# A transformer block with routed experts: another order of its beginning, and of the scores of its last two groups

## Chip, cores and metric

One Trainium2 chip, one core. The metric is device time in microseconds of one execution. The engines are TensorE (matrix products into PSUM; the profile calls it PE, and PEld its loading of stationary operands), VectorE (DVE), ScalarE (ACT), GpSimd (POOL) and SyncE (SP), which here only issues DMAs. Each engine runs its own list of instructions in order and waits on semaphores.

## What is computed

Sizes: x is 4 x 512 x 256 in float32; 16 heads of 16; 8 experts, each 256 to 1024 to 256, with at most 320 tokens each.

```python
xn = layernorm(x)                                  # no scale, no shift
qkv = xn @ Wqkv.T + bqkv
attn = softmax(q @ k.T / 4) @ v                    # per batch of 512 tokens and head
attn = attn @ Wo.T + bo
logits = xn @ gate.T                               # 2048 x 8
e = argmax(logits);  p = softmax(logits)[e]
rank = how many earlier tokens chose the same e    # in order of tokens
slot = e * 320 + rank, if rank < 320               # else the token is dropped
y[slot] = gelu(xn[token] @ wi[e]) @ wo[e]
out = x + attn + p * y[slot]
```

## The kernel before

All products that need float32's precision are made of float32r parts: an operand is copied by ScalarE as its "high" part, VectorE (or GpSimd) subtracts it from the original for the "low" part, and a product is three matmuls, high x high, low x high and high x low (`product`, L1132 to L1134). So everything that TensorE multiplies in the front passes first a turn (transposition, L1127) into PSUM, then ScalarE's copy, then VectorE's subtraction.

The front works on four batches b of 512 tokens, each four tiles t of 128. For each batch: SP loads it; VectorE takes the statistics (`bn_stats`, `bn_aggr`, L848 and L851), adds the epsilon; ScalarE takes the root; VectorE the reciprocal and the normalised tokens `xn` (L859); TensorE turns them (`turn_tokens`); ScalarE makes `xT_h` (`tokens_high`, L675), VectorE `xT_l` (`tokens_low`, L890). Then TensorE makes the values and the gate's logits of each of the four tiles (`values`, 264 columns), and four query/key products of 512 columns per batch (`queries_keys`, 16 in all). ScalarE takes the values out to `vg` (`values_out`, L699); the query/key results go as high and low parts to DRAM (`parts_high`, `parts_low`, SP's store L399). Before any of it, the weights, loaded on ScalarE's queue, are turned and split too (`weights_high`, `weights_low` after the change; L681 and L886). `keep_warm` lets TensorE multiply ones while it waits.

Tokens are routed in two rounds r, batches 0 and 1, then 2 and 3. VectorE picks the expert of each token (`choose_experts`: five small instructions on `vg`, giving `onehb`); TensorE counts the chosen experts by tile (`count`); VectorE copies the counts (`tile_counts`, `countsb`, L925); TensorE makes the ranks (`rank`, L1182 and L1183); VectorE turns them into slots (`slots`, ending in `to_slot`, L942). Each round's `to_slot` raises `s_index` by one. GpSimd waits for 1 ahead of its first scatter of 128 rows and for 2 ahead of its ninth; sixteen scatters (L479) write `xn` to their slots in DRAM, which GpSimd filled with zeros earlier. SP stores eight query/key parts, waits for all scatters, and loads the rows of expert 0 (`load_rows`, `xd_even`), with which the experts start.

The orders of all engines are written out by hand. TensorE's order of the front, before:

```python
            values(0, range(2))
            turn_tokens(1)
            values(0, range(2, TB))
            values(1, range(TB))
            turn_tokens(2)
            queries_keys(0)
            queries_keys(1)
            count(0)
            turn_output_weights()
            values(2, range(2))
            rank(0)
            turn_tokens(3)
            values(2, range(2, TB))
            queries_keys(2)
            values(3, range(TB))
```

Attention then works on 16 groups g of four heads of one batch. A group has eight `scores` (two matmuls into two of six PSUM banks each, L1401), eight exponentials on ScalarE (`exponential`, L817) and four `weigh` (eight matmuls with the values, L1419; in the last group `weigh_last`, L1436). Ahead of them stand the row maxima of the group, two groups in advance (`max_scores`, L1287, reduced by VectorE, L1006): GpSimd splits them (`split_max`, L536 and L538), TensorE turns them (`turn_max`), ScalarE copies them to `mrow` (L757), and SP sends them in four transfers (`load_max`, L426) into a row of `stack`, so that the score product subtracts them. `MAXED` is 14: the last two groups have no maxima of later groups to make. TensorE runs `scores(g, 0)` of a group behind a wait for its maxima row.

## Time and profile before

| | us |
|---|---|
| median of 3 runs | 368.13 |
| lowest, highest | 366.86, 368.53 |
| profiled execution | 366.49 |
| its span, first to last instruction | 364.7 |
| busy in it: TensorE | 350.4 |
| VectorE | 274.2 |
| ScalarE | 251.1 |
| GpSimd | 201.0 |

The profile is of one execution, whose own time stands beside its span; starts are counted from the span's start. TensorE's granted clock is 1.000 as a mean of the span. Matmuls are pipelined, and their ends are modelled, so consecutive ones overlap in a timeline; the distance between two starts tells what one costs. An idle time in brackets is the engine's own, and the name behind the arrow is what ended it.

### The profile page before, as it was taken

The numbers are of one execution on the slowest core, as the hardware profiler recorded it, in microseconds if no ns is written. First come the engines' busy times: TensorE is split into PE (matmuls) and PEld (weight loads), VectorE is DVE, ScalarE is ACT, GpSimd is POOL, SyncE is SP. The second block draws the span as 40 slices with busy tenths as digits, with TensorE's granted clock in tenths as the row PEclk, the third lists the DMA queues.
The fourth block names the chain that finished last, engine by engine and source line by source line (L and its number), as shares of the span: only waits on it lengthen the run. The fifth ranks groups of instructions, "written<-read, shape, count | busy, mean of one in ns | idle before, by whom it ended". The sixth has DMA issues, their size and how long they took to land.

```text
span 364.7 us, 6698 instructions
## 1 busy us (share of the span) xinstructions
PE 350.4 (96%) x2515; PEld 237.4 (65%) x2515; DVE 274.2 (75%) x382; ACT 251.1 (69%) x344; POOL 201.0 (55%) x281
## 2 busy tenths in 40 slices
PE   7999998999999999999989999999999999999895
PEld 7879777999999989899953333443444344444233
DVE  3996664644738686856579999999999999999424
ACT  1656764765856556575746787887878978787890
POOL 3104747174383335443253467896888859868530
PEclk9999999999999999999999999999999999999999
DMA  7479978997877467752134233072622518010011
GB/s 244 136 281 322 343 250 281 393 323 259 230 228 210 151 202 197 246 143 79 39 92 129 59 95 84 10 168 61 152 84 70 126 42 212 24 53 11 1 61 58
DMA packets 37052, 56.03 MB, mean 154 GB/s; under 512 B 4238, under 2 KB 23964, under 8 KB 37020
## 3 DMA queue, kind: packets, MB, share of 16 engines
q1 hardware_dynamic: 28528, 34.54, 28.5%
q0 software_dynamic: 7264, 19.87, 20.3%
q10 hardware_dynamic: 1228, 1.19, 1.0%
q8 instruction: 20, 0.33, 0.4%
q14 instruction: 12, 0.10, 0.1%
HBM read 37.37 MB, written 17.83 MB: 151 GB/s over the span
## 4 chain that ended last, share of the span: by engine, by line
PE 81%; DVE 8%; ACT 3%; issue 2%; DMA 2%; POOL 2%; ACTq 0%; SPq 0%; DVEq 0%; POOLq 0%
PE ps L1132 15%; PE ps L1419 14%; PE ps L1134 13%; PE ps L1133 13%; PE ps L1287 10%; PE ps L1401 10%; PE ps L1127 4%; DVE negm L1006 3%; ACT probs L817 2%; DMA acc<-in_L_attn_hidden_states 2%; PE ps L1436 1%; DVE stats L848 1%; POOL acc L603 1%; DVE xT_l L890 1%; DMA xd_even<-slots_scratch 1%
## 5 line engine op out<-in xcount | busy, mean ns | idle before, releaser
L1006 DVE TENSOR_REDUCE negm<-ps 128x2 f32<-128x1024 f32 x128 | 150.0, 1212 | 11.4 <-PE ps L1287 9.9
L817 ACT ACTIVATE probs<-ps 128x1024 f32<-128x1024 f32 x128 | 127.2, 1023 | 30.8 <-PE ps L1401 29.4
L469 POOL TENSOR_TENSOR wo_l<-raw_wo,wo_h 128x1024 fp32r<-128x1024 f32 x16 | 38.4, 2406 | 64.5 <-ACT wo_h L695 64.5
L1419 PE MATMUL ps<-probs,vslot 128*32 128x512 f32 (+1 forms) x584 | 66.7, 528 | 0.3 <-ACT probs L817 0.3
L1287 PE MATMUL ps<-stack 48*128 48x512 f32 x256 | 56.9, 451 | 1.8 <-DVE negm L1006 1.3
L1401 PE MATMUL ps<-stack 50*128 50x512 f32 x256 | 58.2, 461 | 0.4 <-ACT probs L817 0.2
L1032 DVE TENSOR_TENSOR hidden<-g,hidden 128x640 fp32r<-128x640 f32 x28 | 29.4, 1052 | 38.1 <-ACT hidden L772 37.8
L1401 PEld LDWEIGHTS ps<-stack 50*128 50x128 f32 x256 | 23.3, 183 | 42.5 <-DVE negm L1006 20.8
L506 POOL DMA_DIRECT2D stack<-parts_scratch x96 | 48.9, 525 | 0.4 <-PE ps L1134 0.4
L1287 PEld LDWEIGHTS ps<-stack 48*128 48x128 f32 x256 | 23.5, 184 | 27.8 <-ACT probs L817 17.1
L1132 PE MATMUL ps<-xdT_h,wi_h 128*128 128x320 f32 x128 | 40.1, 314 | 0.8 <-DVE xdT_l L953 0.8
L1134 PE MATMUL ps<-xdT_l,wi_h 128*128 128x320 f32 x128 | 39.5, 308 | 0.0
L1133 PE MATMUL ps<-xdT_h,wi_l 128*128 128x320 f32 x128 | 39.5, 308 | 0.0
L1132 PE MATMUL ps<-hidden,wo_h 128*128 128x320 f32 x112 | 36.0, 322 | 0.0
L766 ACT ACTIVATE g<-ps 128x640 f32<-128x640 f32 x32 | 22.6, 706 | 17.7 <-PE ps L1134 17.3
L1134 PE MATMUL ps<-hidden,wo_h 128*128 128x320 f32 x112 | 34.6, 309 | 0.0
L1133 PE MATMUL ps<-hidden,wo_l 128*128 128x320 f32 x112 | 34.6, 309 | 0.0
L479 POOL DMA_INDIRECT slots_scratch<-xn,to_slot x16 | 15.6, 975 | 18.2 <-DVE to_slot L942 13.6
L1419 PEld LDWEIGHTS ps<-probs,vslot 128*32 128x32 f32 x584 | 11.6, 108 | 20.4 <-issue 19.5
L1132 PEld LDWEIGHTS ps<-xdT_h,wi_h 128*128 128x128 f32 x128 | 24.0, 188 | 1.0 <-issue 1.0
L1133 PEld LDWEIGHTS ps<-xdT_h,wi_l 128*128 128x128 f32 x128 | 24.1, 188 | 0.0
L1134 PEld LDWEIGHTS ps<-xdT_l,wi_h 128*128 128x128 f32 x128 | 24.0, 188 | 0.0
(174 smaller groups left out, 624.3 us busy)
## 6 DMA issues: line engine op xcount, KB each, us to landing
stack<-parts_scratch POOLq DMA_DIRECT2D x96, 128.0 KB, 3.6
raw_wi<-in_L_ffn_wi SPq DMA_DIRECT2D x16, 512.0 KB, 4.6
raw_wo<-in_L_ffn_wo SPq DMA_DIRECT2D x16, 512.0 KB, 4.9
parts_scratch<-parts SPq DMA_DIRECT2D x16, 512.0 KB, 6.5
slots_scratch<-zeros POOLq DMA_DIRECT2D x1, 2560.0 KB, 10.1
acc<-in_L_attn_hidden_states SPq DMA_DIRECT2D x4, 512.0 KB, 5.4
expert_rows_scratch<-y_rows SPq DMA_DIRECT2D x8, 256.0 KB, 2.2
out<-acc SPq DMA_DIRECT2D x3, 512.0 KB, 3.0
```

What stands on the lines that cost most here:

```text
L469: pool.tensor_tensor(piece(k, wi_l, wo_l), piece(k, raw_wi, raw_wo), piece(k, wi_h, wo_h).bitcast(F32), ALU.subtract).then_inc(w_lo[k], 1)
L506: pool.dma_start(dst.bitcast(F32), src[half]).then_inc(d_stack[p % 4], 16)
L766: act.activation(g32[:, j % 2, :, :], pair, ACT.Gelu).then_inc(s_gelu, 1)
L817: act.activation(probs[:, st, HP * pr:HP * pr + HP, :], ps[:, 2 * slot:2 * slot + 2, :], ACT.Exp, scale=SCALE).then_inc(s_exp, 1)
L1006: dve.tensor_reduce(negm[:, g % 2, c:HG * TB:8], ps[:, slot:slot + 2, :], AX_X, ALU.max, negate=True).then_inc(s_red, 1)
L1032: dve.tensor_tensor(inner[e][:, tiles, LOW, :], g32[:, j % 2, :, :], inner[e][:, tiles, HIGH, :].bitcast(F32), ALU.subtract).then_inc(s_gl, 1)
L1132: pe.matmul(dst, wh, xh, start=first, stop=False)
L1133: pe.matmul(dst, wl, xh, start=False, stop=False)
L1134: return pe.matmul(dst, wh, xl, start=False, stop=last)
L1287: last = pe.matmul(ps[:, bank + half, :], head_pair(g, pr, half, False, MAX_ROW)[:, t * P:(t + 1) * P], head_pair(g, pr, half, True, MAX_R ...
L1401: last = pe.matmul(ps[:, 2 * (at % 3) + half, :], head_pair(g, pr, half, True, ROWS)[:, st * P:(st + 1) * P], head_pair(g, pr, half, False ...
L1419: last = pe.matmul(ps[32 * j:32 * j + 32, 6, col], vslot[:, u, st, j, :], probs[:, st, HP * pr + side, col], start=(st == 0), stop=(st == ...
```

## The change

The weights of the values, the gate's rows and the bias are loaded first, on a semaphore of their own (`d_w_values`), and turned first; the weights of queries and keys follow (`d_w`, now two loads). The first batch of x is loaded in two halves. 92 warm products become 40, and 24 become 16.

VectorE's list is cut finer: statistics, variance, reciprocal and normalisation of a batch are separate calls, placed between the low parts. Batch 3 is normalised by ScalarE (`xn = rstd * x + shift`), for which VectorE makes `shift`.

TensorE makes all four values tiles of batch 0, turns batch 1, makes two query/key products and turns the output weights ahead of batch 1's values; a third query/key product goes ahead of `count(0)`, and `rank(0)` stands right behind it, with the first half of batch 2's values behind the rank. Query/key product 3 now stands ahead of batch 3's values (`QK_FIRST` is 4). The orders of ScalarE and VectorE follow.

At the end, group 14's scores 2 and 3 stand ahead of the turn of group 15's maxima, and score 0 of group 15, with its wait for the maxima row, stands ahead of `weigh(14, 2)`.

```diff
     QK_BANKS = (4, 5, 2)
-    QK_FIRST = 3
+    QK_FIRST = 4
+    SCALAR_NORMALISES = 3
     RAW_AT = (5, 7, 9, 11)
     LOW_AT = (12, 14)
-    XT_BANKS = (0, 4, 0, 0)
+    XT_BANKS = (0, 0, 0, 0)
     HIDDEN_BANKS = (0, 6)
...
         warm = new("warm", [P, 1], F32)
+        shift = new("shift", [P, TB], F32)
         dump = new("dump", [P, NT], F32)
...
         d_x = [sem(f"d_x{b}") for b in range(B)]
+        d_x_first, d_w_values, s_rstd = sem("d_x_first"), sem("d_w_values"), sem("s_rstd")
         d_w, d_small, d_zero = sem("d_w"), sem("d_small"), sem("d_zero")
         s_const, s_pool, s_warm = sem("s_const"), sem("s_pool"), sem("s_warm")
-        s_ln, s_var, s_root, s_xn = sem("s_ln"), sem("s_var"), sem("s_root"), sem("s_xn")
+        s_shift, s_ln, s_var, s_root, s_xn = sem("s_shift"), sem("s_ln"), sem("s_var"), sem("s_root"), sem("s_xn")
         s_wT, s_wTh, s_wTl = sem("s_wT"), sem("s_wTh"), sem("s_wTl")
...
-        LOADS_W, LOADS_SMALL = 4, 1
+        LOADS_W, LOADS_SMALL = 2, 1
         STACK_LOADS = 4 * NTERM
...
         def _(sp):
-            for b in range(B):
+            sp.dma_start(acc[:, 0:TB // 2, :], x_tiles[0][:, 0:TB // 2, :]).then_inc(d_x_first, 16)
+            sp.dma_start(acc[:, TB // 2:TB, :], x_tiles[0][:, TB // 2:TB, :]).then_inc(d_x[0], 16)
+            for b in range(1, B):
                 if b == 2:
...
         def _(act):
-            act.dma_start(w_rows[:], wqkv_in.rearrange("(m p) d -> p m d", p=P)).then_inc(d_w, 16)
+            w_tiles = wqkv_in.rearrange("(m p) d -> p m d", p=P)
+            act.dma_start(w_rows[:, QK_TILES:, :], w_tiles[:, QK_TILES:, :]).then_inc(d_w_values, 16)
+            act.dma_start(gate_rows[:], gate_in).then_inc(d_w_values, 16)
+            act.dma_start(b_rows[:], bqkv_in.rearrange("(m p) -> m p", p=P)).then_inc(d_w_values, 16)
+            act.dma_start(w_rows[:, 0:QK_TILES, :], w_tiles[:, 0:QK_TILES, :]).then_inc(d_w, 16)
             act.dma_start(wo_rows[:], wo_in.rearrange("(m p) d -> p m d", p=P)).then_inc(d_w, 16)
-            act.dma_start(gate_rows[:], gate_in).then_inc(d_w, 16)
-            act.dma_start(b_rows[:], bqkv_in.rearrange("(m p) -> m p", p=P)).then_inc(d_w, 16)
             act.dma_start(bias[:], bo_in.rearrange("(a d) -> a d", a=1).to_broadcast([P, D])).then_inc(d_small, 16)
...
                     yield wT_h[:, kt, 512:512 + VG], ps[:, 4 + kt, 0:VG]
+                yield b_cols[:], ps[:, 3 + KT, 3 * P:3 * P + 3 * KT]
                 for kt in range(KT):
                     yield wT_h[:, kt, 0:512], ps[:, 2 + kt, :]
-                yield b_cols[:], ps[:, 7, 0:3 * KT]
...
             act.activation(warm[:], warm[:], ACT.Sqrt)
+            banks = list(weight_banks())
...
+            def weights_high(n):
+                dst, src = banks[n]
+                act.wait_ge(s_wT, n + 1 if n < KT else n)
+                act.activation(dst, src, ACT.Copy).then_inc(s_wTh, 1)
...
+            def normalise_tokens(b):
+                act.wait_ge(s_shift, 1)
+                for t in range(TB):
+                    last = act.activation(xn[:, b * TB + t, :], acc[:, b * TB + t, :], ACT.Identity, bias=shift[:, t:t + 1],
+                                          scale=rstd[:, b, t:t + 1])
+                last.then_inc(s_xn, 1)
...
             root(0)
-            for n, (dst, src) in enumerate(weight_banks()):
-                act.wait_ge(s_wT, n + 1)
-                act.activation(dst, src, ACT.Copy).then_inc(s_wTh, 1)
-                if n == KT - 1:
-                    tokens_high(0)
-                    root(1)
+            weights_high(0)
+            weights_high(1)
+            weights_high(2)
+            tokens_high(0)
+            weights_high(3)
+            weights_high(4)
+            root(1)
             act.wait_ge(s_wTh, 2 * KT + 1)
...
-            values_out(0)
-            values_out(1)
+            for t in range(TB):
+                values_out(t)
             tokens_high(1)
+            parts_high(0)
             root(2)
-            for t in range(2, 2 * TB):
+            parts_high(1)
+            act.wait_ge(s_wT, 5)
+            act.activation(woT[:], ps[:, 3, :].rearrange("p (k d) -> p k d", k=KT), ACT.Copy).then_inc(s_wTh, 1)
+            for t in range(TB, 2 * TB - 1):
                 values_out(t)
+            root(3)
+            values_out(2 * TB - 1)
             tokens_high(2)
-            root(3)
-            parts_high(0)
-            parts_high(1)
-            act.wait_ge(s_wT, 6)
-            act.activation(woT[:], ps[:, 2, :].rearrange("p (k d) -> p k d", k=KT), ACT.Copy).then_inc(s_wTh, 1)
+            normalise_tokens(3)
+            parts_high(2)
             values_out(2 * TB)
...
             values_out(2 * TB + 3)
-            parts_high(2)
+            parts_high(3)
             for t in range(3 * TB, NT):
...
-            def statistics(b):
-                dve.wait_ge(d_x[b], 16)
+            def partial_statistics(b):
                 for t in range(TB):
+                    if b == 0 and t == 0:
+                        dve.wait_ge(d_x_first, 16)
+                    if t == (TB // 2 if b == 0 else 0):
+                        dve.wait_ge(d_x[b], 16)
                     last = dve.bn_stats(stats[:, t, :], acc[:, b * TB + t, :])
                 chain(ln, s_ln, last)
...
+            def variance(b):
                 for t in range(TB):
...
+            def inverse_deviation(b):
+                dve.wait_ge(s_root, b + 1)
+                dve.reciprocal(rstd[:, b, :], vare[:, b, :]).then_inc(s_rstd, 1)
...
+            def shift_of_tokens(b):
+                dve.wait_ge(s_rstd, b + 1)
+                dve.scalar_tensor_tensor(out=shift[:], in0=mv[:, b, :, 0], scalar=-1.0, in1=rstd[:, b, :],
+                                         op0=ALU.mult, op1=ALU.mult).then_inc(s_shift, 1)
...
             def normalise_tokens(b):
-                dve.wait_ge(s_root, b + 1)
-                chain(ln, s_ln, dve.reciprocal(rstd[:, b, :], vare[:, b, :]))
+                dve.wait_ge(s_rstd, b + 1)
                 for t in range(TB):
...
             dve.tensor_tensor(tiles_before[:], m_same[:], m_later[:], ALU.mult).then_inc(s_mask, 1)
-            statistics(0)
+            partial_statistics(0)
+            variance(0)
+            inverse_deviation(0)
             normalise_tokens(0)
-            statistics(1)
             banks = list(weight_banks())
...
                 dst, src, high = banks[n]
-                dve.wait_ge(s_wTh, n + 1)
+                dve.wait_ge(s_wTh, n + 1 if n == 0 else n + 2)
                 dve.tensor_tensor(dst, src, high.bitcast(F32), ALU.subtract).then_inc(s_wTl, 1)
...
             weights_low(1)
+            partial_statistics(1)
             tokens_low(0)
+            variance(1)
+            inverse_deviation(1)
             normalise_tokens(1)
...
-            statistics(2)
-            tokens_low(1)
-            normalise_tokens(2)
             weights_low(2)
             weights_low(3)
-            statistics(3)
+            partial_statistics(2)
+            tokens_low(1)
+            variance(2)
+            inverse_deviation(2)
+            normalise_tokens(2)
+            partial_statistics(3)
+            variance(3)
+            inverse_deviation(3)
+            shift_of_tokens(3)
             choose_experts(0)
...
             tile_counts(0)
-            normalise_tokens(3)
             slots(0)
+            parts_low(0)
+            parts_low(1)
             tokens_low(3)
-            for n in range(QK_FIRST):
-                parts_low(n)
+            parts_low(2)
+            parts_low(3)
             choose_experts(1)
...
-            keep_warm(92, 0)
+            keep_warm(40, 0)
...
                 pe.wait_ge(s_xn, b + 1)
-                if b >= 2:
-                    pe.wait_ge(s_xTl, 2 * b - 3)
+                if b >= 1:
+                    pe.wait_ge(s_xTl, b)
                 for kt in range(KT):
...
-            pe.wait_ge(d_w, 16 * LOADS_W)
+            pe.wait_ge(d_w_values, 48)
             for kt in range(KT):
...
                     turn(ps[:, 4 + kt, m * P:(m + 1) * P], w_rows[:, 4 + m, k], ident[:])
+                if kt == KT - 1:
+                    turn(ps[:, 4 + kt, 3 * P:3 * P + 3 * KT], b_rows[:], ident[0:3 * KT, 0:3 * KT])
                 turn(ps[:, 4 + kt, 2 * P:2 * P + E], gate_rows[:, k], ident[0:E, 0:E]).then_inc(s_wT, 1)
             turn_tokens(0)
+            pe.wait_ge(d_w, 16 * LOADS_W)
             for kt in range(KT):
...
                 last.then_inc(s_wT, 1)
-            turn(ps[:, 7, 0:3 * KT], b_rows[:], ident[0:3 * KT, 0:3 * KT]).then_inc(s_wT, 1)
             def turn_output_weights():
-                pe.wait_ge(s_wTl, 3)
+                pe.wait_ge(s_wTl, 4)
                 for kt in range(KT):
                     for m in range(KT):
-                        last = turn(ps[:, 2, kt * D + m * P:kt * D + (m + 1) * P], wo_rows[:, m, kt * P:(kt + 1) * P], ident[:])
+                        last = turn(ps[:, 3, kt * D + m * P:kt * D + (m + 1) * P], wo_rows[:, m, kt * P:(kt + 1) * P], ident[:])
                 last.then_inc(s_wT, 1)
...
                     pe.wait_ge(s_wTl, 4)
-                if n == 2:
-                    pe.wait_ge(s_wTh, 6)
                 if n > 2:
...
-            keep_warm(24, 6)
+            keep_warm(16, 6)
             pe.wait_ge(s_wTl, 2)
-            pe.wait_ge(s_wTh, 5)
-            values(0, range(2))
+            values(0, range(TB))
             turn_tokens(1)
-            values(0, range(2, TB))
+            queries_keys(0)
+            queries_keys(1)
+            turn_output_weights()
             values(1, range(TB))
             turn_tokens(2)
-            queries_keys(0)
-            queries_keys(1)
+            queries_keys(2)
+            pe.wait_ge(s_wTh, 6)
             count(0)
-            turn_output_weights()
+            rank(0)
             values(2, range(2))
-            rank(0)
             turn_tokens(3)
             values(2, range(2, TB))
-            queries_keys(2)
+            queries_keys(3)
             values(3, range(TB))
...
             for g in (MAXED, GROUPS - 1):
-                pe.wait_ge(d_mrow[g % 2], 64 * (g // 2) + 64)
-                scores(g, 0)
+                if g == MAXED:
+                    pe.wait_ge(d_mrow[g % 2], 64 * (g // 2) + 64)
+                    scores(g, 0)
                 scores(g, 1)
                 weigh(g - 1, TB - 1)
-                if g == MAXED:
-                    pe.wait_ge(s_prj, 2 * PAIRS - 5)
-                    pe.wait_ge(s_mev, g + 1)
-                    turn_max(g + 1)
                 for st in range(TB - 1):
...
                     scores(g, 2 * st + 3)
+                    if g == MAXED and st == 0:
+                        pe.wait_ge(s_prj, 2 * PAIRS - 5)
+                        pe.wait_ge(s_mev, g + 1)
+                        turn_max(g + 1)
                     if g == MAXED and st == TB - 2:
...
                         project(PAIRS - 3, 1)
+                        pe.wait_ge(d_mrow[(g + 1) % 2], 64 * ((g + 1) // 2) + 64)
+                        scores(g + 1, 0)
                     if g == MAXED:
...

```

## Rows read from the trace of the kernel before

**Rows 1.** Chain of waits, first 15 us: start us, us, what.

```profile
6.52 1.42 DVE stats L848 x4
...
9.03 1.38 DVE xn L859 x4
...
14.29 0.36 PE ps L1132
```

**Rows 2.** Timeline of TensorE: start us, us, line, operation, tiles, count, [idle before].

```profile
15.83 1.04 PE L1127 MATMUL ps<-ident,xn 128*128 128x128 f32 x8
...
26.63 0.37 PE L1132 MATMUL ps<-wT_h,xT_h 128*128 128x264 f32 x1
...
28.20 0.20 PE L1182 MATMUL ps<-onehb,earlier 128*128 128x64 bf16 x1
...
28.46 1.09 PE L1127 MATMUL ps<-ident,xn 128*128 128x128 f32 x8
...
56.97 0.76 PE L1127 MATMUL ps<-ident,xd_even 128*128 128x128 f32 x5 [0.97 <-DMA xd_even<-slots_scratch]
```

**Rows 3.** Waits of SP's queue, first 60 us: in total, times, longest.

```profile
SPq L395 <- DMA slots_scratch<-xn,to_slot: 8.2, 1, 8.2
```

**Rows 4.** Timeline of GpSimd: indirect transfers.

```profile
30.80 1.05 POOL L479 DMA_INDIRECT slots_scratch<-xn,to_slot  x1 [13.62 <-DVE to_slot L942]
...
41.09 0.97 POOL L479 DMA_INDIRECT slots_scratch<-xn,to_slot  x1 [0.31 <-issue]
...
50.00 0.97 POOL L479 DMA_INDIRECT slots_scratch<-xn,to_slot  x1 [0.30 <-issue]
...
200.05 1.06 POOL L592 DMA_INDIRECT xn<-expert_rows_scratch,from_slot  x1 [0.55 <-issue]
```

**Rows 5.** Timeline of VectorE, 12 to 40 us.

```profile
12.93 1.22 DVE L890 TENSOR_TENSOR xT_l<-ps,xT_h 128x1024 fp32r<-128x1024 f32 x1
...
17.96 1.22 DVE L890 TENSOR_TENSOR xT_l<-ps,xT_h 128x1024 fp32r<-128x1024 f32 x1 [0.38 <-ACT xT_h L675]
...
26.33 0.28 DVE L925 CAST countsb<-ps 64x128 bf16<-64x128 f32 x1 [0.22 <-PE ps L1173]
...
29.76 0.17 DVE L942 TENSOR_TENSOR to_slot<-c_d,dump 128x8 int32<-128x8 f32 x1
...
39.56 0.17 DVE L942 TENSOR_TENSOR to_slot<-c_d,dump 128x8 int32<-128x8 f32 x1
```

**Rows 6.** Timeline of TensorE, last two groups.

```profile
341.78 0.27 PE L1127 MATMUL ps<-ident,mpart 128*32 128x128 f32 x1 [1.22 <-POOL mpart L538]
...
344.71 1.07 PE L1419 MATMUL ps<-probs,vslot 128*32 128x512 f32 x8 [0.34 <-ACT probs L817]
...
348.27 0.73 PE L1401 MATMUL ps<-stack 50*128 50x512 f32 x4
```

**Rows 7.** Timeline of ScalarE, last two groups.

```profile
342.58 1.02 ACT L817 ACTIVATE probs<-ps 128x1024 f32<-128x1024 f32 x1 [1.22 <-PE ps L1401]
...
348.87 7.54 ACT L817 ACTIVATE probs<-ps 128x1024 f32<-128x1024 f32 x8 [0.59 <-PE ps L1401]
```

**Rows 8.** Timeline of ScalarE, first tile's tokens.

```profile
11.70 1.02 ACT L675 ACTIVATE xT_h<-ps 128x1024 fp32r<-128x1024 f32 x1 [0.64 <-PE ps L1127]
```

**Rows 9.** Timeline of SP: issues of experts' weights and of the last maxima row.

```profile
25.85 1.57 SPq L378 DMA_DIRECT2D raw_wi<-in_L_ffn_wi  x2
...
343.78 2.55 SPq L426 DMA_DIRECT2D stack<-mrow  x4
```

**Rows 10.** DMA from 347.0 to 347.5 us: queue, packets, MB, share.

```profile
q1 hardware_dynamic: 8, 0.00, 2.2%
```

**Rows 11.** Windows over the warm products (L1122): stretch, busy us, (records).

```profile
6.10:6.60 0.50, 0.50 (x8) 0.50 (x7) 1.00 1.06 373
6.60:7.10 0.50, 0.50 (x13) 0.50 (x11) 1.00 1.05 367
```

## Prediction

> **What bounds the kernel now.** I read the chain of waits first, then the timelines of the engines over the first 60 us, then the last 25 us. The change touches these two stretches alone. Between them (experts, then attention up to its last two groups) the orders stay, so what the front gains or loses comes through 1:1.
>
> *Front.* The chain starts with the first tile of x, whose statistics begin at 6.52; the values products start at 14.29 [rows 1]. From there TensorE has hardly a gap, yet it does not end the front: before it turns expert 0's rows at 56.97 it idles 0.97 us for the transfer xd_even<-slots_scratch [rows 2], and SP had stood 8.2 us waiting for the sixteen scatters [rows 3]. GpSimd issues these at a pitch of (50.00 - 30.80)/15 = 1.28 us [rows 4], starting after the first `to_slot` (29.76 + 0.17 = 29.93) and using the second (39.56 + 0.17 = 39.73) from the ninth on [rows 5]. So the front ends by: first index, sixteen scatters, landing, reading back. TensorE's products have about 1 us of room beside it.
>
> *End.* TensorE idles 1.22 us before the turn of group 15's maxima, waiting for GpSimd's split [rows 6], and ScalarE 1.22 and 0.59 us before two exponentials; its last eight follow each other without a gap [rows 7].
>
> **Front, part by part.**
>
> *First product.* x's first tile comes in two transfers of 256 KB. The bytes are the same and share the DMA engines with the weights as before, so I keep its landing at 6.5. Two of the four statistics (1.42 in all) now run ahead of it, so that the normalised tile is ready 0.67 earlier than 9.03 + 1.38 = 10.41 [rows 1]. ScalarE's copy of the turned tokens, 11.70 to 12.72 [rows 8], then ends at 12.05. VectorE's low part of them waited until 12.93 [rows 5] behind the statistics and the variance of tile 1; the variance now stands behind it, so it starts at 12.06, and the first values product at 14.29 - 0.87 = 13.42. The values' weights, first on their queue now, have time until TensorE turns the tokens at 9.9. Were x to land at 5.5 or 7.5, this moves by about -0.5 (then the landing of tile 1 binds) or +1.
>
> *From there to the rank.* Two values tiles took 15.83 - 14.29 = 1.54 [rows 1, 2]. Four come first now, with 0.2 us of waiting for the copy of the first: turn of tile 1 at 16.6, and its low part, which began 17.96 - 15.83 = 2.13 after the turn [rows 2, 5], at 18.75. TensorE's stall there is filled with two query/key products and the output weights. But from 18.75 VectorE has an unbroken list: low part 1.22, variance, root and reciprocal 1.09 (6.52 + 1.42 to 9.03), normalise 1.38, statistics 1.42, again 1.09 and 0.2 for the new shift, choosing experts in five small instructions of 0.25 (the six behind the rank took 29.93 - 28.46), low part of tile 2 1.22, counts 0.28 [rows 1, 2, 5]. That is 9.15 us less 0.3 of overlaps: counts ready at 27.6. TensorE reaches the count product at about 26.0, waits 0.4 us for the experts chosen and then, since the rank stands right behind the count, 1.2 us more, because VectorE copies the counts only behind the low part of tile 2. Before, the counts were ready at 26.33 + 0.28 = 26.61, and the rank came at 28.20, behind half of tile 2's values [rows 2, 5]. Now it comes at 27.75, and TensorE is free at 28.0 instead of 28.46: 0.46 us earlier. The first index follows 1.47 us after: 29.47.
>
> *The second index.* Query/key product 2 has changed places with product 3, which is equal work; but half of tile 2's values, 28.20 - 26.63 = 1.57 us [rows 2], was ahead of the rank and is behind it. The distance of the two indices was 39.73 - 29.93 = 9.80; it becomes 11.37. GpSimd comes to its ninth scatter 41.09 - 0.30 - 29.93 = 10.86 us after the first index. So it will stand 0.5 us at its second wait, where it stood none. The first scatter had started 0.87 us after its index, and a first indirect transfer with nothing to wait for had 0.55 us idle ahead of it where the others have 0.30 [rows 4]; so I take 0.45 for waking: ninth scatter 11.82 behind the first index instead of 11.16, +0.66 (bounds +0.51, with the usual 0.30, and +1.08, with the whole 0.87). Front: -0.46 + 0.66 = **+0.2 us**, bounds -0.4 and +1.5 with those of the landing.
>
> *Costed at nothing.* Tile 3's normalisation goes to ScalarE: four instructions of 256 columns, bounded by VectorE's own 1.38 for the four [rows 1] and by 1.02 each, which ScalarE took for 1024 columns [rows 8]: 1.4 to 4.1 us. They start at 25.9, behind the copy of tile 2, and are wanted at 29.5, so at the upper end 0.5 us would show. VectorE's 1.38 us saved there shorten nothing, since they stood behind the counts. The parts' copies and the two more DMA issues lie in idle time of ScalarE and SP. The zeros of the slots are there at 25.85, when SP's load behind them starts [rows 9], 3.6 us ahead of the first index.
>
> **End.** Two scores of group 14 now go ahead of the turn, into the gap. ScalarE can win 1.22 + 0.59 = 1.81 of idle time [rows 7]. TensorE wins less: the turn stays at 341.78, because GpSimd's chain ahead of the split is the same. It saves the two scores (four products, 0.7), its 0.34 idle at 344.71 [rows 6] and about 0.1 later: 1.15. Then score 0 of group 15 stands ahead of weigh(14, 2). Its maxima row leaves ScalarE 1.2 us earlier, so SP issues it from 342.6 to 345.1 instead of 343.78 to 346.33 [rows 9]; packets of the last transfer were still seen past 347.0 [rows 10], which becomes 345.8, and the row was there when the score ran at 348.27 [rows 6], which becomes 347.1. TensorE comes at 346.2 and waits 0 to 0.85 us, with the weighing queued behind it. I take 0.25, nearest to the packets: end **-0.9 us** (bounds -0.3 and -1.2).
> The Trainium skill (DMA: Bandwidth & Descriptors, Anatomy of one DMA) puts the fixed cost of a DMA at about 2 us, most of it the receipt. Behind the last issue, at 344.5, that gives 346.5, an estimate: a wait of 0.3 and an end of -0.85.
>
> **Sum.** +0.2 - 0.9 = -0.7 us. The profiled execution took 366.49 us around its span of 364.7, so 365.8; the median of the runs is 368.13, 1.64 above it, so I predict 368.13 - 0.7 = 367.4. A measurement here tells a difference of 0.5%, 1.84 us, from none.
>
> **Rivals.**
> 1. *The rank pays in full.* If VectorE's list is shorter than I add up, or x lands a microsecond earlier, and GpSimd's second wait costs nothing, the rank comes at 27.0 or sooner and the front wins 1.0 to 1.6: 1.9 to 2.5 in all, about 366.0. For it: the counts were ready 1.6 us before the rank used them. Against it: the distance of the indices, 11.37 against 10.86, which holds wherever the rank stands. 0.20.
> 2. *The clock stays low (slower).* The warm products ran at half pace until about 6.6 and at full pace from there (8 records in half a microsecond, then 13 [rows 11]): from 1.2 to 2.4 GHz, after unbroken products since 2.6. Forty of them at the slow pace of 0.107 us end at 6.9, hardly past that moment, and then TensorE does little until 13.4. If the clock has not risen by then, the turns of tile 0 and of the weights cost some 0.8 us more and the first four values tiles 3 us more, about 1 us of it absorbed by waits: +2.8 for the front, 368.13 + 2.8 - 0.9 = 370.0. It decides once the rise comes more than 0.3 us later than in this execution. Against it: in this one it comes early enough. 0.12.
> The Trainium skill (TensorE: Matmul & The Clock Gate, What you observe) has the moment of the rise vary from run to run; by that some executions would be hit and others not, and the runs would spread more.
> 3. *The end gives nothing back.* The maxima row lands at its upper bound and GpSimd's waking costs its own: +0.6 - 0.3 = +0.3, 368.4. 0.15.
> My forecast has the rest, 0.53.
>
> **Numbers.** Range: 365.5 (rival 1 at its best) to 369.8 (nearly up to rival 2); my case alone 366.4 to 368.5. Faster by over 0.5% (below 366.3): most of rival 1 and a tail of mine, 0.22. Slower by over 0.5% (above 370.0): most of rival 2, 0.10. Within: 0.68.
>
> **What the next profile would show.** First values product near 13.4 and no stall ahead of tile 1's values; TensorE idle 1 to 1.5 us ahead of the rank, released by `countsb`; GpSimd idle by 0.5 or more ahead of the ninth scatter; in the last two groups no idle time of ScalarE ahead of score 2's exponential, and TensorE perhaps idle for stack<-mrow. I am wrong if the scatters start before 29.5 and run as an unbroken row of sixteen, if the products up to 17 us are twice as long, or if tile 1 of x lands after 11 and holds VectorE.

## The result, and the profile after

The changed kernel takes 364.73 us (median of 9 runs, 363.31 to 365.52) against 367.04 for the kernel before in the same series (9 runs, 366.26 to 368.53): ratio 0.9924, 95% interval 0.9902 to 0.9946. An unchanged copy, run later, gave 364.07 and 0.9905 (0.9879 to 0.9931). I had forecast 367.4 us and a range from 365.5: the time lies below the range. The forecast started from the median in the table of before, 368.13. Of the 2.7 us between forecast and result, 1.1 are this start, as the median of nine runs is 367.04; the other 1.6 are the change, which gave 2.3 us, not 0.7.

In this document "batch" is what the prediction calls a tile of x: 512 tokens.

The profiled execution took 364.73 us around a span of 363.0. Ahead of its last store it is 3.4 us ahead of before (issue at 358.00 against 361.41), of which the last 1.7 us are lost again in the tail, below. In the stages between, nothing moved: from expert 0's first product to the turn of group 15's maxima 282.87 us before, 282.97 after.

Timeline of TensorE, which answers to [rows 2] and the first products of [rows 1]:

```profile
8.74 1.09 PE L1175 MATMUL ps<-ident,xn 128*128 128x128 f32 x8 [0.65 <-DVE xn L897]
...
12.38 0.36 PE L1180 MATMUL ps<-wT_h,xT_h 128*128 128x264 f32 x1 [0.77 <-DVE xT_l L929]
...
15.44 1.04 PE L1175 MATMUL ps<-ident,xn 128*128 128x128 f32 x8
...
26.35 0.20 PE L1232 MATMUL ps<-onehb,earlier 128*128 128x64 bf16 x1 [1.02 <-DVE countsb L967]
...
54.27 0.77 PE L1175 MATMUL ps<-ident,xd_even 128*128 128x128 f32 x5
```

The values start 1.91 us earlier than 14.29, the rank 1.85 earlier than 28.20, and waits for `countsb` as foreseen. Expert 0's rows are turned 2.70 us earlier than 56.97, so another 0.85 us was won between the rank and there.

VectorE, which answers to [rows 1] and [rows 5]:

```profile
4.62 1.58 DVE L876 BATCH_NORM_STATS2 stats<-acc 128x6 f32<-128x256 f32 x4
...
7.30 1.38 DVE L897 TENSOR_SCALAR xn<-acc,mv,rstd 128x256 f32<-128x256 f32 x4
...
17.64 1.23 DVE L929 TENSOR_TENSOR xT_l<-ps,xT_h 128x1024 fp32r<-128x1024 f32 x1 [0.54 <-ACT xT_h L682]
...
26.02 0.27 DVE L967 CAST countsb<-ps 64x128 bf16<-64x128 f32 x1
27.91 0.17 DVE L984 TENSOR_TENSOR to_slot<-c_d,dump 128x8 int32<-128x8 f32 x1
...
39.23 0.17 DVE L984 TENSOR_TENSOR to_slot<-c_d,dump 128x8 int32<-128x8 f32 x1
```

The whole first batch is in by 5.45, where the last two of the four statistics begin. The two indices are 39.40 - 28.08 = 11.32 us apart (9.80 before).

GpSimd's first, ninth and last scatter ([rows 4]), and SP's wait for the sixteen ([rows 3], 8.2 us before):

```profile
28.93 1.05 POOL L484 DMA_INDIRECT slots_scratch<-xn,to_slot  x1 [13.11 <-DVE to_slot L984]
...
39.67 0.97 POOL L484 DMA_INDIRECT slots_scratch<-xn,to_slot  x1 [0.75 <-DVE to_slot L984]
...
48.59 0.97 POOL L484 DMA_INDIRECT slots_scratch<-xn,to_slot  x1 [0.30 <-issue]
```

```profile
SPq L400 <- DMA slots_scratch<-xn,to_slot: 7.4, 1, 7.4
```

SP reads the rows back (xd_even<-slots_scratch) at 51.09, against 53.72 before: 2.50 us behind the last scatter's start, where it was 3.72. I call this time the drain. Its 1.22 us are the part of the front that I had not reckoned with at all.

The end, TensorE ([rows 6]), ScalarE ([rows 7]) and SP ([rows 9]):

```profile
339.18 0.27 PE L1175 MATMUL ps<-ident,mpart 128*32 128x128 f32 x1 [0.55 <-POOL mpart L543]
...
343.69 0.49 PE L1449 MATMUL ps<-stack 50*128 50x512 f32 x2
344.11 1.06 PE L1467 MATMUL ps<-probs,vslot 128*32 128x512 f32 x8
...
347.64 1.07 PE L1484 MATMUL ps<-probs,vslot 128*32 128x256 f32 x16 [0.38 <-DVE turned L1102]
```

```profile
341.06 5.61 ACT L842 ACTIVATE probs<-ps 128x1024 f32<-128x1024 f32 x6 [0.34 <-PE ps L1449]
347.13 1.94 ACT L842 ACTIVATE probs<-ps 128x1024 f32<-128x1024 f32 x2 [0.46 <-PE ps L1449]
349.24 3.77 ACT L842 ACTIVATE probs<-ps 128x1024 f32<-128x1024 f32 x4 [0.17 <-PE ps L1449]
```

```profile
339.84 2.55 SPq L431 DMA_DIRECT2D stack<-mrow  x4
```

The score at 343.69, which needs that row, has no wait ahead of it. It runs 1.9 us behind the start of the row's last issue, 341.8. From the turn of the maxima to the last weighing it is 353.07 - 339.18 = 13.89 us, against 356.47 - 341.78 = 14.69 before: 0.80 us won.

**One execution against many.** Each execution comes with its span and its mean granted clock, and these differ by more than some of the effects: the 31 executions of before with a clock under 0.998 have a median span of 366.9, the 45 others 365.1. So I read small effects from the executions with a clock of 0.998 or more. There the changed kernel and its copy have 361.65 (median of 10: seven from 361.6 to 362.0, three from 362.9 to 363.7, the profiled one among them, whose tail is told of below): 3.45 us less than before. That agrees with the 3.4 us of work in the traces. Effects below 1 us among the variants rest on such selected executions, often three to seven of them, and on one trace each. By the intervals of all runs only weights_whole (0.9969 to 1.0007) lies apart from the changed kernel (0.9902 to 0.9946).

### The profile page after: what moved, and what is told of

It is laid out like the page before. It is cut to its first block, busy times and chain, and to the rows that moved or that the text cites. A ratio compares the mean times of both kernels' runs of the same rounds, so it can differ in the third digit from the quotient of the medians.

```text
span 363.0 us, 6584 instructions
## 1 busy us (share of the span) xinstructions
PE 347.3 (96%) x2455; PEld 234.4 (65%) x2455; DVE 274.8 (76%) x379; ACT 252.5 (70%) x348; POOL 201.1 (55%) x281
## 4 chain that ended last, share of the span: by engine, by line
PE 78%; DVE 9%; POOL 4%; issue 3%; DMA 2%; ACT 2%; SPq 0%; ACTq 0%; DVEq 0%; POOLq 0%
PE ps L1467 15%; PE ps L1180 14%; PE ps L1182 12%; PE ps L1181 12%; PE ps L1335 10%; PE ps L1449 10%; PE ps L1175 4%; DVE negm L1054 3%; POOL slots_scratch L484 2%; DMA acc<-in_L_attn_hidden_states 1%; DVE xT_l L929 1%; DVE xn L897 1%; PE ps L1484 1%; DMA slots_scratch<-xn,to_slot 1%; POOL acc L608 1%
## 5 line engine op out<-in xcount | busy, mean ns | idle before, releaser
L1080 DVE TENSOR_TENSOR hidden<-g,hidden 128x640 fp32r<-128x640 f32 x28 | 30.7, 1101 | 36.9 <-ACT hidden L797 36.5
```

Source lines behind the costliest of these rows:

```text
L1080: dve.tensor_tensor(inner[e][:, tiles, LOW, :], g32[:, j % 2, :, :], inner[e][:, tiles, HIGH, :].bitcast(F32), ALU.subtract).then_inc(s_gl, 1)
```

## The experiments

"First values" and "rank" are the starts of TensorE's first product of each, and "expert 0" is the start of its first product with expert 0's rows. "Index" is the end of `to_slot`; "drain" is the time from the start of the sixteenth scatter to SP's reading back; "ahead of the last store" ends with the issue of the last part of `out`. The ratios are of all comparable runs, to the kernel before in the same series; its median was 367.04 beside after, 366.94 beside x_whole to three_first and end_old, 367.91 beside ninth_late, end_only, loads_only and warm_24, and 367.60 beside the last four. Times inside a trace are each of one execution.

| kernel | median, us | ratio (95%) | span at clock 0.998 or more (n) | first values | rank | index 1, 2 | drain | expert 0 |
|---|---|---|---|---|---|---|---|---|
| before | 367.04 | 1 | 365.1 (45) | 14.29 | 28.20 | 29.93, 39.73 | 3.72 | 58.91 |
| after | 364.73 | 0.9924 (0.9902-0.9946) | 362.9 (5), with its copy 361.65 (10) | 12.38 | 26.35 | 28.08, 39.40 | 2.50 | 56.21 |
| x_whole | 364.52 | 0.9915 (0.9891-0.9939) | 362.3 (3) | 14.03 | 28.21 | 29.95, 41.27 | 2.48 | 58.43 |
| weights_whole | 366.85 | 0.9988 (0.9969-1.0007) | none of 12 | 15.06 | 29.03 | 30.76, 42.08 | 2.49 | 58.96 |
| three_first | 364.95 | 0.9935 (0.9911-0.9959) | 362.25 (4) | 12.43 | 26.40 | 28.13, 39.26 | 3.41 | 57.24 |
| ninth_late | 365.07 | 0.9953 (0.9922-0.9983) | 362.6 (6) | 12.34 | 26.30 | 28.03, 39.37 | 2.50 | 57.30 |
| end_old | 364.57 | 0.9926 (0.9898-0.9953) | 362.4 (3) | 12.35 | 26.32 | 28.05, 39.37 | 2.49 | 56.40 |
| end_only | 366.18 | 0.9964 (0.9940-0.9989) | 364.4 (10) | 14.40 | 28.29 | 30.03, 39.82 | 3.71 | 59.07 |
| loads_only | 365.72 | 0.9957 (0.9928-0.9986) | 362.9 (5) | 13.80 | 27.71 | 29.45, 39.25 | 2.98 | 57.84 |
| warm_24 | 364.85 | 0.9919 (0.9891-0.9947) | 363.1 (6) | 14.16 | 28.50 | 30.23, 41.55 | 2.48 | 58.31 |
| after_again | 364.07 | 0.9905 (0.9879-0.9931) | 361.6 (5) | 12.44 | 26.41 | 28.14, 39.45 | 2.48 | 56.42 |
| warm_gap | 365.75 | 0.9941 (0.9919-0.9963) | 362.8 (7) | 12.58 | 26.56 | 28.29, 39.61 | 2.48 | 57.95 |
| x_whole_warm | 366.16 | 0.9959 (0.9937-0.9980) | 363.1 (6) | 12.81 | 26.78 | 28.51, 39.83 | 2.50 | 58.31 |
| loads_only_warm | 366.38 | 0.9959 (0.9938-0.9981) | 363.2 (5) | 12.72 | 26.65 | 28.38, 38.19 | 2.89 | 57.36 |

**When x lands: x_whole and weights_whole.** The first loads batch 0 in one transfer, the second loads the weights in one:

```diff
 x_whole
-            sp.dma_start(acc[:, 0:TB // 2, :], x_tiles[0][:, 0:TB // 2, :]).then_inc(d_x_first, 16)
-            sp.dma_start(acc[:, TB // 2:TB, :], x_tiles[0][:, TB // 2:TB, :]).then_inc(d_x[0], 16)
+            sp.dma_start(acc[:, 0:TB, :], x_tiles[0]).then_inc(d_x[0], 16)
 weights_whole
-            act.dma_start(w_rows[:, QK_TILES:, :], w_tiles[:, QK_TILES:, :]).then_inc(d_w_values, 16)
+            act.dma_start(w_rows[:], w_tiles).then_inc(d_w_values, 16)
...
-            act.dma_start(w_rows[:, 0:QK_TILES, :], w_tiles[:, 0:QK_TILES, :]).then_inc(d_w, 16)
```

> The changed kernel with the first tile-batch of x loaded in one transfer of 512 KB instead of two halves. Theory A: the early landing comes from the small first load of weights on the other queue, and the split only lets two of four statistics start ahead of the last byte. Then x is there at about 5.5 us, all statistics follow it (start 5.5 instead of 4.62 and 5.45), the normalised tile and all behind it come 0.7 us later, and the whole is 0.7 us slower. Rival: the split itself speeds the transfer; then x lands at 6.5 as before the change and the whole is 1.7 us slower.

> The changed kernel with all 768 KB of the query, key and value weights in one first transfer, as before the change, the split of x kept. Theory A: this transfer is what held x back; x's second half lands near 6.5 us instead of 5.45, the turns of the values' weights wait until 8 to 9 us, the first values product comes 1.0 to 2 us later than 12.4, and the whole is 1.0 to 2 us slower. Rival (the split of x brought it): x's second half at 5.5, and the whole slower by less than 0.5 us.

With x whole, its statistics start at 5.57, 0.95 us ahead of before; the reciprocal comes at 7.87, 0.78 behind the changed kernel. With the weights whole, the first half of x is there at 4.62 all the same, but the reciprocal comes at 9.03, later than before the change (8.81), and the whole gain of the kernel is gone. That is more than the landing: the values come 2.68 us later than in the changed kernel, where I had expected 1 to 2, and the clock has a part in it (below). So what moved x is the size of the weights' transfer ahead of it, and behind small weights splitting x gives 0.8 us on top. The DMA engines show it. From 4.5 to 6.5 us, packets, MB and share of 16 engines; q1 is SP's queue with x, q10 ScalarE's with the weights. Before:

```profile
q10 hardware_dynamic: 532, 0.54, 76.3%
q1 hardware_dynamic: 208, 0.20, 28.1%
```

After:

```profile
q1 hardware_dynamic: 622, 0.61, 86.8%
q10 hardware_dynamic: 155, 0.15, 22.2%
```

Nearly the same bytes, and full engines in both, but not in the same order: while the 768 KB of weights were in front, x got a quarter of the engines; behind 256 KB it soon has them nearly alone.

The split helps only behind small weights. In weights_whole the second half landed at 7.38 (I had expected 6.5), 0.86 us later than the whole batch before the change. From 3.5 to 5.5 us q1 had 2.9% of the engines there and q10 94.2%, against 35.8% and 62.7% before. Why the same 768 KB held back a split x for longer is not shown.

The values product of x_whole came 1.65 us late, though, not 0.7. The other 0.9 us are the turns of the first tokens, which ran at the lower clock (below); at full clock its span is 0.65 us above the changed kernel's, so x's split is worth 0.7.

**What is in front of the scatters: three_first.** The parts of query/key product 3 back behind the gap, as before:

```diff
-    QK_FIRST = 4
+    QK_FIRST = 3
...
-            parts_high(3)
...
-            parts_low(3)
...
             values(2, range(2, TB))
-            queries_keys(3)
             values(3, range(TB))
```

> The changed kernel with query/key product 3 (its copies and its store too) put back behind the values of tile-batch 3, so that only three such products stand ahead. Theory A, backlog: before the change the end of the front was set by the DMA engines, which had five 512 KB stores and the scatters still to move after 40 us; the fourth store ahead of the gap at 38 to 42 us is what took 1.2 us off the time from the last scatter's issue to its landing. Then the second index comes 1.4 us earlier, GpSimd no longer waits 0.45 us for it, the last scatter is issued 0.45 earlier, and still the scatters land 0.7 to 1.2 us later than in the changed kernel (3.3 to 4 us after the last issue instead of 2.4), so the whole is 0.7 to 1.2 us slower. Theory B, issue only: the landing follows the last issue by a constant; then the whole is 0.45 us faster.

The second index came only 0.14 us earlier, not 1.4, since the values of batch 3 now wait for their tokens (TensorE):

```profile
31.66 0.39 PE L1178 MATMUL ps<-wT_h,xT_h 128*128 128x264 f32 x1 [0.91 <-DVE xT_l L928]
```

But the drain went from 2.50 to 3.41 us, and expert 0 from 56.21 to 57.24. In the 2 us behind the start of the last scatter the queues moved the following (q0 has the scatters, q1 the stores of the parts; packets, MB, share). Before, from 50.0:

```profile
q0 software_dynamic: 191, 0.54, 80.0%
q1 hardware_dynamic: 31, 0.04, 7.0%
```

After, from 48.59:

```profile
q0 software_dynamic: 155, 0.41, 56.6%
```

three_first, from 48.44:

```profile
q1 hardware_dynamic: 217, 0.41, 58.2%
q0 software_dynamic: 100, 0.31, 47.0%
```

Up to the reading back that makes 0.67 MB of scatters and stores before, 0.93 in three_first, and 0.41 after. Before, the engines were full from 42 to 50 us (share 1.02 to 1.03), and the stores of 512 KB had most of them: q0 had 18.5% of the engines, q1 83.3%. After, it was 33.4% and 60.6%, and the engines were full only until 48. With four products ahead of the gap, the fourth store of 512 KB is issued at 33.62 instead of 40.41, and SP's last of the eight at 43.3 instead of 44.6 (three_first) or 45.0 (before). So the swap is no equal trade: it moves a store out of the way of the scatters, and the drain is 0.91 us shorter for it. Undoing it costs 0.6 us by the spans at full clock. The bytes alone do not order the drains, though: before, 0.67 MB took 3.72 us, and in loads_only 0.65 MB took 2.98.

What the drain alone costs three_first does not tell, because its TensorE was late as well. Ahead of expert 0's rows stand 24 warm products, in after and in three_first:

```profile
52.69 1.51 PE L1170 MATMUL ps<-onesb 128*128 128x128 bf16 x24
```

```profile
54.00 1.51 PE L1168 MATMUL ps<-onesb 128*128 128x128 bf16 x24
55.35 0.71 PE L1173 MATMUL ps<-ident,xd_even 128*128 128x128 f32 x5
```

They start 1.31 us later, and the turn follows them at 55.35 without a wait, so with a short drain it could not have come sooner. The reading back is 0.76 us later, expert 0 1.03.

**Is it the scatters that bind: ninth_late.** Two fills of 0.5 us on GpSimd between its second wait and the ninth scatter:

```diff
...
                     pool.wait_ge(s_index, 2)
+                    pool.memset(woT_h[:].bitcast(F32), 0.0).then_inc(s_late, 1)
+                    pool.memset(woT_l[:].bitcast(F32), 0.0).then_inc(s_late, 1)
+                    pool.wait_ge(s_late, 2)
```

> The changed kernel with two fills of unused tiles (512 columns each, about 1.1 us together) on GpSimd ahead of the ninth scatter, behind its wait for the second index. Theory A: in the changed kernel the issue of the scatters binds the front, the DMA backlog being gone 0.5 us or more before; then the delay passes through nearly whole, 0.8 to 1.2 us slower. Rival: the DMA backlog still binds; then the last scatter is issued 1.1 us later and lands at the same time as in the changed kernel, and the whole is the same within 0.3 us.

The ninth scatter starts 1.02 us later (40.69), the sixteenth 1.04, the reading back 1.04, expert 0 1.09, and the span at full clock is 0.95 longer. The delay passes whole: the chain index, scatters, drain ends the front, and TensorE idles 1.17 us for the rows there. In the changed kernel the two are nearly level: TensorE shows no wait ahead of the rows in after and 0.23 us in its copy, against 0.97 before. So a later scatter costs its full time, but by these rows an earlier one would win little as long as the 24 warm products stand there. It also means that the front could win 2.70 us only because TensorE's own list moved too: those products start at 52.69, against 54.49 before.

**The two ends: end_old and end_only.** The changed kernel with the old order of the last two groups, and the kernel before with the new one alone:

```diff
 end_old, the loop over the last two groups
-                if g == MAXED:
-                    pe.wait_ge(d_mrow[g % 2], 64 * (g // 2) + 64)
-                    scores(g, 0)
+                pe.wait_ge(d_mrow[g % 2], 64 * (g // 2) + 64)
+                scores(g, 0)
                 scores(g, 1)
                 weigh(g - 1, TB - 1)
+                if g == MAXED:
+                    pe.wait_ge(s_prj, 2 * PAIRS - 5)
+                    pe.wait_ge(s_mev, g + 1)
+                    turn_max(g + 1)
...
-                    if g == MAXED and st == 0:
-                        pe.wait_ge(s_prj, 2 * PAIRS - 5)
-                        pe.wait_ge(s_mev, g + 1)
-                        turn_max(g + 1)
...
-                        pe.wait_ge(d_mrow[(g + 1) % 2], 64 * ((g + 1) // 2) + 64)
-                        scores(g + 1, 0)
```

> The changed kernel with the order of the last two groups as before the change. The trace pair gives the end 0.8 us (3.4 us ahead at the last weighing, 2.6 at the turn of the maxima). Theory: 0.8 us slower, ScalarE again idle 1.2 and 0.6 us ahead of two exponentials. Rival: the end's gain is an effect of the front's shift, and undoing its order costs less than 0.3 us.

> The kernel before with only the order of the last two groups changed. Theory: the last weighing 0.8 us earlier, and the whole 0.8 us faster than before. Rival, that the two parts need each other: no difference.

From the turn of the maxima to the last weighing, the old order takes 14.69 us (before) and 14.70 (end_old), the new one 13.89 (after) and 13.89 (end_only). At full clock end_old's span is 0.75 above after, end_only's 0.7 below before. The end is worth 0.7 to 0.8 us, and adds to the front. The medians of all runs don't show that for end_old (364.57 against 364.73); there the spread covers it.

**The loads alone: loads_only.** The kernel before with the changed loads, their waits and the forty warm products; its order of work kept. The cut leaves out the loads themselves, which are as in the change.

```diff
-            keep_warm(92, 0)
+            keep_warm(40, 0)
-            pe.wait_ge(d_w, 16 * LOADS_W)
+            pe.wait_ge(d_w_values, 48)
...
             turn_tokens(0)
+            pe.wait_ge(d_w, 16 * LOADS_W)
```

> The kernel before with the loads of the changed one (x's first batch in halves, the values' weights, gate and bias first) and 40 warm products instead of 92, all orders behind it as before. Theory A (landing starts it, the DMA backlog of stores ends it): x lands near 5.5, the first values product comes 1.0 to 1.5 us earlier than 14.3, everything on TensorE, the stores too, moves with it, and the front ends 1.0 to 1.5 us earlier: the whole is 1.0 to 1.5 us faster than before. Rival, that the new orders made the gain: less than 0.5 us faster.

Its profiled execution starts the values only 0.49 us earlier than before, because the clock fell (below). At full clock its span is 2.2 us below before, more than the 1.0 to 1.5 I had expected: of the 3.45 us, the loads give 2.2, the end 0.7 to 0.8, and the new order of the front, with the swap in it, the remaining half microsecond. This split is of spans of selected executions, each good to a few tenths.

**The clock: warm_24, warm_gap, x_whole_warm, loads_only_warm, after_again.** Fewer warm products at the start, or fourteen more in the pause ahead of the first tokens:

```diff
 warm_24
-            keep_warm(40, 0)
+            keep_warm(24, 0)
 warm_gap, x_whole_warm, loads_only_warm
+            keep_warm(14, 0)
             turn_tokens(0)
```

> The changed kernel with 24 instead of 40 warm products at the start. Theory: the clock rose at about 6.6 us behind unbroken products; 24 at the slow pace end at 5.2, so the clock is still low when TensorE turns and multiplies up to 12 us or more, the turns and the first values tiles run at double length, and the whole is 1 to 3 us slower, as my rival 2 had it. Rival: the loads' turns that follow keep TensorE busy enough, and it makes no difference.

> The changed kernel once more, unchanged, beside the next three. Two questions. (1) Its profiled span ended 3.6 us after the issue of the last store ended, where most other kernels' spans ended 1.9 to 2.0 us after; it had an instruction packet of queue 8 among the packets of that store. Theory A (the tail is a matter of when that packet comes, and belongs to the one execution): the time between end of issue and end of span is 1.9 to 2.0 us here if no such packet lies among the store's, 3.4 to 3.7 us if one does. Theory B (the changed kernel always has the long tail): 3.4 to 3.7 us whatever the packet does. (2) The ratio to the kernel before should come out at 0.991 to 0.994 again.

> The changed kernel with fourteen warm products more between the turned values' weights and the turns of the first tokens, where TensorE waited 0.65 us for the normalized tokens. Theory A (that pause did not cost the clock: the granted clock of its profiled execution is 1.00 throughout and the turns ran at full pace): the first values product starts within 0.15 us of the changed kernel's 12.38 us, or up to 0.3 us later where the products outlast the wait, and the time is that of the unchanged copy within 0.3%. Theory B (in part of the executions the clock falls in that pause, which is where the spread of 363.3 to 365.5 us of its nine runs comes from): the profile may look the same, but the median goes down by 0.5 to 1.5 us against the unchanged copy.

> The kernel with x loaded by one transfer, with the same fourteen products in the pause of 1.30 us ahead of the turns of the first tokens, after which it had turned them in 1.97 us instead of 1.09, at a granted clock of 0.50 from 10 to 12 us. Theory A (the pause let the clock fall, and that, not x, is the other half of its lost 1.65 us): the eight turns take about 1.1 us at a clock of 1.00, the first values product starts at 14.03 - 0.9 = 13.1 us, give or take 0.2. Theory B (the slow turns come from something else, such as the later pace of the warm products ahead): the turns still take 1.9 to 2.0 us and the first values product stays at 14.0.

> The kernel before with the changed loads alone, with the same fourteen products in its pause of 1.43 us ahead of the turns of the first tokens (granted clock 0.50 from 10 to 12 us). Theory A (clock): the turns go from 1.6 to 1.1 us, the first values product starts at 13.80 - 0.9 = 12.9 us, give or take 0.3, rank with it, and expert 0 at 57.84 - 0.9 = 56.9 unless the drain of the stores takes it back. Theory B: the first values product stays at 13.8 us and nothing after it moves.

x_whole, windows of TensorE: stretch, busy us, (matmuls), granted clock, DMA share, GB/s.

```profile
9.00:10.00 1.00, 0.48 (x2) 0.61 0.52 31
10.00:11.00 1.00, 1.00 (x6) 0.50 0.60 156
11.00:12.00 1.00, 1.00 (x7) 0.50 1.02 362
```

x_whole_warm, the same:

```profile
9.00:10.00 1.00, 0.82 (x8) 1.00 0.44 34
10.00:11.00 1.00, 1.00 (x12) 1.00 0.68 195
```

Granted 0.50 is 1.2 GHz, 1.00 is 2.4. In x_whole TensorE had idled 1.30 us for the tokens (to 9.52), and turned them in 1.97 us; with the pause filled it takes 1.09, and the values start at 12.81, not 14.03. loads_only (pause 1.43, values at 13.80) goes to 12.72 in the same way. The changed kernel pauses 0.65 us in one trace and 0.31 in the other, three_first 1.03, and all turn in 1.09. weights_whole pauses 2.24 us, and none of its twelve executions has a clock above 0.995. warm_24 shows the same from its start: its first tokens take 1.97 us and the sixteen warm products behind them 1.91 instead of 1.06 (though its row of granted clocks shows 1.00 there, so the pace of the products tells more than that row). Its six executions, all with a clock of 0.998 or more, have a span 1.45 us above the changed kernel's selected ones. The ratio of all runs does not show it (0.9919 against 0.9924), since the changed kernel's other executions are longer.

The Trainium skill (TensorE: Matmul & The Clock Gate, What you observe) has the rise vary from run to run. These rows agree as far as they go: the forty warm products took 4.45 us in after and 3.92 in x_whole.

Filling the pause of the changed kernel gains nothing, and neither warmed kernel carries its gain through. warm_gap met neither of its theories: its median, 365.75, is 1.7 us above the copy's, where one had the same time within 0.3% and the other a shorter one. warm_gap's front is 0.2 us late up to the reading back (51.26), and then it loses 1.5 us more. TensorE:

```profile
56.01 0.77 PE L1175 MATMUL ps<-ident,xd_even 128*128 128x128 f32 x5 [1.60 <-DMA xd_even<-slots_scratch]
```

From SP's issue to this turn it is 4.75 us, and 4.85 in x_whole_warm, where it was 3.2 to 3.6 in the eleven without fillers in the first pause, before among them, and 4.04 in loads_only_warm (a packet of queue 8 from 51.5, right behind the issue at 51.38). In the half microsecond from 53.5 (x_whole_warm: from 54.0) a packet of queue 8, which carries instructions, lies among those of the transfer, whose last packets then trickle in until 55.0. The pause grows to 1.60 us (1.66 in x_whole_warm), and the clock goes down to a mean of 0.79 from 56 to 64 us. Pauses of 0.97 to 1.17 us at the same place (before, end_only, ninth_late, loads_only_warm) left it at 1.00. The fillers are themselves instructions and may be what moved the fetch: in after it came at 60 or later. That this packet is what delays the transfer is read from its place in the trace, not tried; the next paragraph has more such places.

**The tail.** In after, the span ends 3.62 us behind the last issue (358.00 + 1.38). From 359 to 363 us, DMA queues:

```profile
q1 hardware_dynamic: 533, 0.50, 38.0%
q8 instruction: 1, 0.02, 1.8%
```

after_again, the same program, had no such packet among its last store's, and a tail of 1.93 us:

```profile
q1 hardware_dynamic: 560, 0.52, 38.8%
```

In after, x_whole, end_old, x_whole_warm and loads_only_warm the packet falls among the last store's, and the tails are 3.4 to 3.7 us; the nine other traces have 1.9 to 2.0. In three_first it comes behind the store, past 362, in loads_only some 4 us ahead of its issue, and before has none there. after_again, however, lost 1.4 us in the middle. From 188 to 194 us its granted clock was 0.76, 0.50 and 0.89 by steps of 2 us, where after had 1.00; the window from 190 to 200:

```profile
190.00:200.00 10.00, 9.61 (x66) 0.88 0.30 86
```

weights_whole and end_old show such a dip (0.91 over 184 to 204 us), the others not. By those three steps a dip takes 1.7 us of full clock, an estimate, close to the 1.8 us between the two groups of executions of before. So two executions of one program have spans of 363.0 and 362.9 for two unlike reasons, where 361.6 is what it takes with neither.

## Why the prediction was wrong

Two terms of the front failed: the landing of x, kept at 6.5, and the drain, whose change the sum left at nothing. My own sign of being wrong came too: the scatters started at 28.93, before 29.5.

**Step by step, from before to expert 0's first product** (predicted +0.2, measured -2.70 us):

1. *"The bytes are the same and share the DMA engines with the weights as before, so I keep its landing at 6.5."* This is the first step that failed. The sum of bytes was the same, their order was not: the second half landed at 5.45. The first values product came at 12.38, where I had 13.42; 1.04 us. I had priced a landing at 5.5 at -0.5 only, since I let batch 1's landing bind; it did not: its statistics start at 9.29 without a wait.
2. *From there to the rank.* The list of VectorE was right in kind and 0.2 us too long: from the low part of batch 1 to the counts it took 26.29 - 17.64 = 8.65, where I had 8.85. TensorE's wait ahead of the rank was 1.02 against my 1.2. Rank at 26.35, not 27.75: 1.04 of these 1.40 us are step 1.
3. *Second index.* The distance was 11.32 against my 11.37. GpSimd idled 0.75 ahead of its ninth scatter; of the 1.85 us won at the first index 1.41 were left at the sixteenth, a loss of 0.44 where I had 0.66. Being woken by an index that comes late took 0.27, not 0.45.
4. *"Query/key product 2 has changed places with product 3, which is equal work."* This is the second step that failed. Equal in products, not for the DMA engines: a store leaves early, and the scatters are drained 1.22 us sooner. My sum had no term for what lies between the last scatter and the reading back. The front "ends by: first index, sixteen scatters, landing, reading back" was there, with the landing as a constant. three_first put back 0.91 of the 1.22 us. The cause of the rest stays open: loads_only, with the old products ahead of the gap, has 2.98.

In sum: 1.39 us for the first index (steps 1 and 2), 0.22 for the scatters, 1.22 for the drain, 0.07 behind it: 2.90 us, the difference of +0.2 and -2.70.

**The end** came out near, 0.8 us against 0.9, partly by luck. The maxima row was in time, where I had put 0.25 us of waiting; but the two scores, the idle time and the rest saved 0.80 us and not 1.15. The wait of 0.38 ahead of the last group's first weighing is not new: it stood before too (351.04, for ScalarE's `probs`) and now ends with VectorE's `turned` (L1102). ScalarE's 1.22 and 0.59 us shrank to 0.34, 0.46 and 0.17.

**Rival 1** (366.0) had the right direction, and one of its conditions, x landing a microsecond earlier, held; its other one did not, as GpSimd's second wait cost its 0.44. It missed the drain as well. I gave it 0.20 because I argued about the length of VectorE's list and not about which queue's packets filled the engines ahead of 6.5 us, which the DMA view of before shows.
**Rival 2** (370.0) did not happen in the changed kernel, but its mechanism is there: with 24 warm products instead of 40 the selected spans are 1.45 us longer, and a pause of 1.3 us ahead of the first tokens costs 0.9 at the next turn. I had it at the first rise alone; it is as near at the pause behind it. **Rival 3** is excluded by end_old and end_only: the end gave 0.8 us in both pairs of traces.
The normalisation that I had costed at nothing was nothing: ScalarE normalised batch 3 in 2.06 us from 24.55, ahead of the 29.5 at which I wanted it.

## What to carry to other kernels

When two queues share full DMA engines, equal bytes do not mean equal landing: here x, loaded whole, came 0.95 us sooner once the transfer beside it was 256 KB and not 768. Look at the packets by queue in that stretch before keeping a landing time, and try small transfers first for what is needed first. Where a front ends with scatters being drained, each large store that falls among them is a term of the sum, also when the compute that makes it only changes places. And compare executions at equal granted clock before reading effects under 1%: here it turned a difference of -0.16 us between the medians of after and end_old into +0.75.

## What the runs showed of the hardware that I had not expected

- Instruction fetches show in the DMA queues: in after 20 packets of queue 8 with 0.33 MB in all over the span, about 16 KB each, one every 13 to 27 us. The Trainium skill (Runtime: NRT & Kernel Launch, Instruction fetch mechanics) has engines refill in blocks of 16 KiB and calls the cost mostly hidden. The size agrees. Where such a packet lay within the last store, the tail was some 1.4 to 1.8 us longer (5 traces against 9 without), and where it lay within the gather of expert 0's rows the transfer took 1.2 to 1.6 us longer (2 traces). That is where the packets stand in these traces; no experiment moved one alone.
- TensorE's granted clock fell to 0.50 behind pauses of 1.30 and 1.43 us in the first 10 us of a program, and stayed at 1.00 behind 0.31, 0.65 and 1.03. Near 55 us it fell behind 1.60 and 1.66, and stayed at 1.00 behind 0.97 to 1.17.
- Of two executions of the same program, one dipped from 188 to 194 us (0.50 from 190 to 192), which cost 1.4 us, and one did not. What decides it stays open.
